# Strip rows by transfers from one product per batch in a 16-head attention, and an earlier o normalization in a causal attention

**Trace summary.** How to read it: one execution, slowest core, us unless ns; L and a number is a source line. 1 busy time by engine, 2 the same in 40 slices (tenths; PEclk the granted TensorE clock), 3 DMA queues, 4 the chain that set the end, 5 groups by cost and what they waited for, 6 DMA issues and landing times.

```text
span 1298.0 us, 22282 instructions
## 1 busy us (share of the span) xinstructions
PE 1148.4 (88%) x8240; PEld 779.4 (60%) x8272; DVE 833.3 (64%) x1900; ACT 830.2 (64%) x1849; POOL 410.7 (32%) x391
## 2 busy tenths in 40 slices
PE   5999999999999986888888888886777898998997
PEld 3455555554555533566666666665455787777996
DVE  4867677677767716777788877785576445445232
ACT  2576777766676674788888888884334454444352
POOL 2410100102010006887777877772231001001000
PEclk8999999999999998999999999999799999999999
DMA  5300000000000001111110111101300000000000
GB/s 158 107 1 17 17 1 17 1 17 1 17 17 1 1 1 33 30 28 23 31 28 22 32 29 23 30 20 40 102 25 9 1 1 1 9 1 9 1 9 9
DMA packets 33532, 29.80 MB, mean 23 GB/s; under 512 B 15204, under 2 KB 26256, under 8 KB 33040
## 3 DMA queue, kind: packets, MB, share of 16 engines
q1 hardware_dynamic: 32992, 27.78, 8.4%
q10 hardware_dynamic: 432, 0.59, 0.1%
HBM read 13.15 MB, written 1.05 MB: 11 GB/s over the span
## 4 chain that ended last, share of the span: by engine, by line
PE 66%; DVE 17%; ACT 8%; issue 5%; POOL 2%; DMA 1%; SPq 0%; POOLq 0%; ACTq 0%; DVEq 0%
PE psum L252 9%; PE psum L227 9%; PE psum L1169 8%; PE psum L236 8%; ACT b_p L771 4%; DVE a_mx L394 3%; PE psum L709 3%; PE psum L662 3%; PE psum L1158 2%; DVE b_t L832 2%; PE psum L1160 2%; PE psum L1159 2%; PE psum L615 2%; PE psum L276 2%; PE psum L693 2%
## 5 line engine op out<-in xcount | busy, mean ns | idle before, releaser
L394 DVE TENSOR_REDUCE a_mx<-psum 128x1 f32<-128x1024 f32 x256 | 304.7, 1221 | 111.5 <-PE psum L252 111.3
L342 ACT ACTIVATE a_p<-psum 128x512 f32<-128x512 f32 x512 | 269.7, 602 | 117.5 <-PE psum L236 116.7
L252 PE MATMUL psum<-a_alone,a_q 128*128 128x512 f32 x512 | 220.2, 437 | 13.2 <-DVE a_mx L394 7.8
L236 PE MATMUL psum<-a_shifted,a_alone 128*128 128x512 f32 x512 | 200.4, 397 | 1.8 <-ACT a_p L342 1.8
L252 PEld LDWEIGHTS psum<-a_alone,a_q 128*128 128x128 f32 x512 | 95.5, 189 | 141.0 <-DVE a_mx L394 81.6
L1301 ACT ACTIVATE d_h<-psum 128x512 f32<-128x512 f32 x128 | 75.9, 598 | 125.5 <-PE psum L1160 120.2
L771 ACT ACTIVATE b_p<-psum,b_mx,b_ss 128x128 f32<-128x128 f32 x256 | 113.8, 455 | 43.4 <-DVE b_mx L900 42.6
L227 PE MATMUL psum<-a_p,a_v 128*9 128x512 f32 x1024 | 133.8, 595 | 2.7 <-ACT a_oT L371 2.7
L1169 PE MATMUL psum<-d_pj,d_h 128*128 128x128 f32 x1024 | 118.5, 275 | 0.8 <-ACT d_h L1301 0.8
L1169 PEld LDWEIGHTS psum<-d_pj,d_h 128*128 128x128 f32 x1024 | 116.8, 192 | 1.9 <-issue 1.2
L236 PEld LDWEIGHTS psum<-a_shifted,a_alone 128*128 128x128 f32 x512 | 95.6, 188 | 31.0 <-ACT a_p L342 16.3
(11 more groups left out here) (195 smaller groups left out, 2289.6 us busy)
## 6 DMA issues: line engine op xcount, KB each, us to landing
b_va<-b_v SPq DMA_DIRECT2D x60, 128.0 KB, 2.3
a_alone<-a_k SPq DMA_DIRECT2D x32, 128.0 KB, 2.4
b_rot<-in_c_rot SPq DMA_DIRECT2D x2, 1024.0 KB, 7.7
d_fc_in<-in_fc_w SPq DMA_DIRECT2D x8, 256.0 KB, 2.6
d_pj<-in_proj_w SPq DMA_DIRECT2D x8, 256.0 KB, 5.0
b_wqkv<-in_wqkv SPq DMA_DIRECT2D x2, 768.0 KB
x<-in_x SPq DMA_DIRECT2D x4, 256.0 KB, 4.5
f_h<-x SPq DMA_DIRECT2D x32, 32.0 KB
```

Of the source, the lines that this page charges most:

```text
L236: mm(out, alone[u // 2 % 2][:, hh, kt * P:(kt + 1) * P], shifted[u % 2][:, :], start=True, stop=True).then_inc(a_soon, 1)
L252: done = mm(out[i], qrows[G % 3][:, q0:q0 + P], alone[G % 2][:, hh, i * BANK:(i + 1) * BANK], start=True, stop=True)
L342: act.activation(probs[t % PROBS][:, :], out, ACTF.Exp, scale=1.0 / float(DH0) ** 0.5).then_inc(a_act, 1)
L394: vec.reduce_max(mx[u % 2][:, qt, hh:hh + 1], psum[:, 2 * (k % 2):2 * (k % 2) + 2, :].rearrange("p a k -> p (a k)"), AXX).then_inc(a_dve, 1)
```

**Timings so far.**

- three runs: 1302.84 us median (1299.56 to 1304.41)
- profiled execution: 1299.74 us, span 1298.0 us
- TensorE's mean granted clock: 0.977
- busy: PE, DVE, ACT, POOL: 1148.4, 833.3, 830.2, 410.7 us
- the chain that ended last: PE 66%, DVE 17%, ACT 8%, issue 5%, POOL 2%, DMA 1%
- L276 (the groups' products): 2% of that chain

**Computes.**

```python
# stage a: 16 heads of 8
q, k, v = ((x @ W).reshape(n, s, 16, 8) for W in (Wq, Wk, Wv))
attn = softmax(einsum('nqhd,nkhd->nqkh', q, k) / sqrt(8), axis=-2)
x = layernorm(2 * x + einsum('nqkh,nkhd->nqhd', attn, v).reshape(n, s, 128) @ Wout)
# stage b: two layers of local attention with 8 heads and a gated feed-forward (not touched)
# stage c: causal attention, 2 query heads of 128, one key and value head, rope
w = softmax(where(causal, einsum('bhtk,bsk->bhts', rope(q), rope(k)) / sqrt(128), -inf))
x = layernorm(x + concat_heads(w @ v) @ Wo.T)
# stage d: 8 experts, the best 2 of each token
h = gelu(einsum('nd,edf->enf', x, fc_w)); eo = einsum('enf,efd->end', h, proj_w)
x = layernorm(x + sum_of_top2(softmax(x @ gate_w), eo))
```

**Modification.** In stage a only group 0 keeps its repeated-column product. For every other group the rows come from one product a batch with plain Wk and Wq (4 pieces of 512 columns, "all"): ACT copies a piece once rounded (`all_hi`) and once whole (`raw`), POOL subtracts (`all_lo`), and 24 transfers of 8 rows (32 KB) a group put the parts of q and k in their strips.

In stage c DVE normalizes o before the experts' additions in odd steps. Before the mixed steps (i < MIX-1), PE runs q, k, v ahead of the projection of o, and DVE the rotation ahead of the residual. ACT copies the transposed x before it exponentiates.

```diff
-        for G in range(NB * NG):
-            for i in range(4):
-                at(soon, PER * HALVES * (G - 1) + 3 + 3 * i if G else -1 + i // 3, "qk", G, i)
+        for i in range(4):
+            at(soon, -1 + i // 3, "qk", 0, i)
+            at(soon, 4 + i + i // 2, "all", 0, i)
+            at(soon, 98 + 3 * i, "all", 1, i)
...
+                    elif kind == "all":                       # TensorE
+                        b, i = use[1:]
+                        j, half = 1 - i // 2, i % 2
+                        out = open_soon(use)
+                        pe.wait_ge(ld_wall, 16 * 2)
+                        pe.wait_ge(a_act, sturn["x", b, half] + 1)
+                        mm(out, wall[:, j, :], xT[b][:, half * BANK:(half + 1) * BANK], start=True,
                            stop=True).then_inc(a_soon, 1)
...
+                        if 4 * b + i >= 2:                    # ScalarE
+                            ac.wait_ge(p_lo, 4 * b + i - 1)
+                        act.copy(all_hi[:, j, cols], out)
+                        act.copy(raw[i % 2][:, :], out).then_inc(a_act, 1)
...
+                    gps.tensor_tensor(all_lo[:, j, cols], raw[i % 2][:, :], all_hi[:, j, cols].bitcast(F32),
+                                      ALU.subtract).then_inc(p_lo, 1)
...
+        def strips(sp, G):
+            b, g = divmod(G, NG)
+            sp.wait_ge(p_zero, 4)
+            for j in (0, 1):
+                if j:
+                    sp.wait_ge(p_lo, 4 * b + 2)
+                    if G >= 2:
+                        sp.wait_ge(a_soon, sturn["s", 2 * PER * HALVES * (G - 1) - 1] + 1)
+                else:
+                    sp.wait_ge(p_lo, 4 * b + 4)
+                    if G >= 3:
+                        sp.wait_ge(a_soon, sturn["shift", HALVES * (G - 3) + HALVES - 1] + 1)
+                parts = (all_hi, all_lo, all_hi) if j else (all_hi, all_hi, all_lo)
+                for hh in range(GH):
+                    src = slice((g * GH + hh) * DH0, (g * GH + hh + 1) * DH0)
+                    for k, part in enumerate(parts):
+                        dst = slice(hh * STRIP + k * DH0, hh * STRIP + (k + 1) * DH0)
+                        if j:
+                            sync.dma_start(alone[G % 2][dst, hh, :].bitcast(F32),
+                                           part[src, j, :].bitcast(F32)).then_inc(ld_alone[G % 2], 16)
+                        else:
+                            sync.dma_start(qrows[G % 3][dst, :].bitcast(F32),
+                                           part[src, j, :].bitcast(F32)).then_inc(ld_q[G % 3], 16)
...
-                    ups(q, (0, 1))                            # TensorE, odd steps
...
+                    if i < MIX - 1:
+                        make_qkv(s + 3)
+                        gate_logits(s - 4)
+                        project_o(s - 2)
+                    else:
+                        project_o(s - 2)
+                        ups(q, (0, 1))
+                        make_qkv(s + 3)
+                        ups(q, (2, 3))
+                        gate_logits(s - 4)
...
-                if odd:                                       # VectorE
-                    experts(i - MIX - 1)
                 u = i - 2
                 if 0 <= u < NU:
...
                     own(vec.reciprocal(mb[:, 3:4], bank[1][:, HS:HS + 1]))
                     vec.tensor_scalar(oc[t % 2][:, h, :], bank[1][:, 0:HS], mb[:, 3:4], None, ALU.mult).then_inc(c_on, 1)
...
+                if odd:
+                    experts(i - MIX - 1)
+                if odd and i < MIX - 1:
+                    rotate(s + 3)
+                    residual(s - 2)
+                elif odd:
+                    residual(s - 2)
+                    rotate(s + 3)
```

More of the change, by code:

```diff
@@ L121, in program @@
         identr = rb("a_identr", [P, P], F32R)
-        wqk = rb("a_wqk", [P, 2, NG, P])
+        wqk = rb("a_wqk", [P, 2, P])
+        wall = rb("a_wall", [P, 2, D])
         aug = rb("a_aug", [P, 2, 3])
@@ L127, in program @@
         qrows = [rb(f"a_q{i}", [P, SEQ], F32R) for i in range(3)]
-        krows = [rb(f"a_k{i}", [P, SEQ], F32R) for i in range(2)]
+        krows = rb("a_k", [P, SEQ], F32R)
+        all_hi, all_lo = rb("a_hi", [P, 2, SEQ], F32R), rb("a_lo", [P, 2, SEQ], F32R)
         alone = [rb(f"a_alone{i}", [P, GH, SEQ], F32R) for i in range(2)]
@@ L188, in program @@
         a_eps, a_rstd, a_ln = sem("a_eps"), sem("a_rstd"), sem("a_ln")
-        p_half, p_fold, p_ones, p_zero, p_qk = (sem("p_half"), sem("p_fold"), sem("p_ones"), sem("p_zero"),
-                                                 sem("p_qk"))
-        ld_alone = [sem(f"ld_alone{i}") for i in range(2)]
+        p_half, p_fold, p_ones, p_zero, p_lo = (sem("p_half"), sem("p_fold"), sem("p_ones"), sem("p_zero"),
+                                                 sem("p_lo"))
+        ld_wall = sem("ld_wall")
+        ld_alone, ld_q = [sem(f"ld_alone{i}") for i in range(2)], [sem(f"ld_q{i}") for i in range(3)]
         v_own = sem("v_own")
+        alone_in, q_in = [16 * GH], [0]
+        for G in range(1, NB * NG):
+            alone_in.append((alone_in[G - 2] if G >= 2 else 16 * GH) + 16 * 3 * GH)
+            q_in.append((q_in[G - 3] if G >= 3 else 0) + 16 * 3 * GH)
         def rows_ready(eng, G, count):
             if G:
-                eng.wait_ge(p_qk, 4 * (G - 1) + count)
+                eng.wait_ge(ld_q[G % 3], q_in[G])
             else:
@@ L206, in open_soon @@
                     pe.wait_ge(a_act, k - 2)
-                    if SOON[k - 3][0:2] == ("qk", 0):
+                    if SOON[k - 3][0] == "qk":
                         pe.wait_ge(a_qk, SOON[k - 3][2] + 1)
@@ L248, in tensor_a @@
                     rows_ready(pe, G, 3 + half)
-                    pe.wait_ge(ld_alone[G % 2], 16 * GH * (G // 2 + 1))
+                    pe.wait_ge(ld_alone[G % 2], alone_in[G])
                     for i in range(HALVES):
@@ L270, in tensor_a @@
                     elif kind == "qk":
-                        G, i = use[1:]
+                        i = use[2]
                         j, half = 1 - i // 2, i % 2
@@ L274, in tensor_a @@
                         pe.wait_ge(ld_wqk, 16 * 2)
-                        pe.wait_ge(a_act, sturn["x", G // NG, half] + 1)
-                        mm(out, wqk[:, j, G % NG, :], xT[G // NG][:, half * BANK:(half + 1) * BANK], start=True,
+                        pe.wait_ge(a_act, sturn["x", 0, half] + 1)
+                        mm(out, wqk[:, j, :], xT[0][:, half * BANK:(half + 1) * BANK], start=True,
+                           stop=True).then_inc(a_soon, 1)
+                    elif kind == "all":
[5 more added lines that the diff above has]
+                        mm(out, wall[:, j, :], xT[b][:, half * BANK:(half + 1) * BANK], start=True,
                            stop=True).then_inc(a_soon, 1)
@@ L328, in scalar_a @@
             act.dma_start(ident[:, :], T["c_ident"]).then_inc(ld_ident, 16)
-            act.dma_start(wqk[:, 1, :, :], T["c_wk"]).then_inc(ld_wqk, 16)
-            act.dma_start(wqk[:, 0, :, :], T["c_wq"]).then_inc(ld_wqk, 16)
+            act.dma_start(wqk[:, 1, :], T["c_wk"]).then_inc(ld_wqk, 16)
+            act.dma_start(wqk[:, 0, :], T["c_wq"]).then_inc(ld_wqk, 16)
             ac.wait_ge(ld_ident, 16)
@@ L347, in scalar_a @@
                     elif kind == "qk":
[L348 to L351, removed]
+                        i = use[2]
+                        j = 1 - i // 2
+                        if i >= 2:
+                            ac.wait_ge(a_qk, i - 1)
                         ac.wait_ge(ld_w0, 16 * 3)
[L353 to L357, removed]
+                        act.activation(near[i % 2][:, :], out, ACTF.Identity, scale=aug[:, j, 1:2],
+                                       bias=aug[:, j, 2:3]).then_inc(a_act, 1)
+                    elif kind == "all":
+                        b, i = use[1:]
+                        j, cols = 1 - i // 2, slice(i % 2 * BANK, (i % 2 + 1) * BANK)
+                        if b:
+                            if j:
+                                ac.wait_ge(ld_alone[(NG - 2) % 2], alone_in[NG - 2])
+                                ac.wait_ge(ld_alone[(NG - 1) % 2], alone_in[NG - 1])
+                            else:
+                                for G in range(1, NG):
+                                    ac.wait_ge(ld_q[G % 3], q_in[G])
+                        if 4 * b + i >= 2:
+                            ac.wait_ge(p_lo, 4 * b + i - 1)
+                        act.copy(all_hi[:, j, cols], out)
+                        act.copy(raw[i % 2][:, :], out).then_inc(a_act, 1)
                     elif kind == "v":
@@ L382, in vector_a @@
                 dv.wait_ge(a_act, k + 1)
-                vec.scalar_tensor_tensor((qrows, krows)[j][0][:, half * BANK:(half + 1) * BANK], bank[4 + k % 3],
+                vec.scalar_tensor_tensor((qrows[0], krows)[j][:, half * BANK:(half + 1) * BANK], bank[4 + k % 3],
```

(91 more changed lines are left out.)

**Predicted.** It took TensorE to set the pace in stage a, a wait for o in the mixed steps, and latency before them. Terms 21 + 12 + 8 = 41 us off 1302.8 gave 1262 us, range 1246 to 1282.

**After the run.** New time over old: 0.971, so faster.

The kernel after took 1264.25 us (median; 1263.71 to 1264.48), the kernel before 1301.39 us over the runs beside it: a ratio of 0.971, 95% interval 0.970 to 0.973. The profiled execution took 1263.71 us, its span (first to last instruction) is 1261.9 us, and TensorE's mean granted clock is 0.973.

The account below looks back on a forecast made before the run.

Parts of the forecast that it names:

- the one for stage a: Stage a, where TensorE sets the pace: 20 products fall away at 1.05 us busy time each, 21 us off.
- the one for the mixed steps: Stage c, mixed odd steps: normalizing o first removes TensorE's 1.65 us wait in nine steps, 15 us, counted as 12.
- the third: Stage c before the mixed steps: with q/k/v ahead, 1.2 us leave the loop in about seven odd steps, 8 us.
- The cut: Mixed steps: of 15 us only 12 counted, since ScalarE's table loads and GELUs may take some back.
- these two leave the loop: Before the mixed steps: q/k/v (0.88 us) and 0.31 us until the rotation starts leave the loop, 1.2 us together.
- The feared loss: Stage a: a group's 12 k transfers, at twice 2.4 us each, stall six groups by 34 us each, about 1465 us.

**Why the prediction was right, and where it was right by luck.**

The measured 1264.25 us lies in the range of 1246 to 1282 us, 2 us from the forecast of 1262 us. That it came so close is in part luck. Of the three terms of the forecast, the one for stage a was 4.6 us too high, the one for the mixed steps 3.1 us too low, and the third was met in size (8 and 7.3 us) by another edit than the one it was put down to. Stage b, which no term was about, took 2.7 us more.

Main cause. The 36.1 us that the span lost are time taken off TensorE's path in two places, and off a chain of short steps in a third. Stage a has 20 fewer products of 512 columns, and is 16.4 us shorter: with those products put back on TensorE alone, nothing else, it was 457.6 us long again (440.0 after, 456.4 before). The mixed steps are 15.1 us shorter since o is normalized ahead of the experts' additions: with the additions first again this part took 294.1 us (278.8 after, 293.9 before), and TensorE's idle time ahead of the projection of o went from 1.8 back to 16.0 us, its value before. Ahead of the mixed steps 7.3 us went, of which 6.2 hang on ScalarE copying the transposed x before it exponentiates.

Stage a, 21 us forecast, 16.4 found. The reason held: TensorE sets the pace there, and the idle time ahead of its largest product stayed small. The price was too high. 1.05 us was the busy time of one product, but records of neighbouring matmuls overlap; two turns with a product take 3.88 to 3.93 us and two without 3.02 us, so a product holds up the turns by 0.86 to 0.91 us, and 20 of them 17 to 18 us. From the 28th maximum to the last, the stage took 399.0 us before, 382.1 after and 399.4 with the products put back alone: 16.9 and 17.3 us for 20 products. The start was 0.5 us longer after, which leaves the 16.4.

The Trainium skill states for true fp32, on the page "FP8 and Floating Point Precision", section "TensorE Precision Notes", four passes through the array. The trace agrees roughly: before, shifted scores and scores of 512 columns on rounded rows start 0.23 us apart (85.01 and 85.24 us, at a granted clock of 1.00), and by four such, as an estimate, a product would cost 0.92 us.

Mixed steps, 15 us worked out and cut to 12, 15.1 found. The wait of 1.65 us for the normalized o behind the additions was read rightly, as were the nine odd steps. The cut was the error: it feared that ScalarE's table loads and GELUs would take some back. They did not, a step is 1.6 us shorter, and 9 x 1.6 = 14.4 us. A small new wait came: ahead of an up TensorE's weight load waits up to 0.5 us for the additions, 3.6 us in seven places, but the step is 1.6 us shorter with it.

Ahead of the mixed steps, 8 us forecast, 7.3 found, from another edit. The prediction credited the order with q, k, v ahead of the projection: their 0.88 us and the 0.31 us until the rotation starts, 1.2 us together, were to leave the loop in each of seven odd steps. With that order undone on TensorE and VectorE and the rest kept, the stretch took 79.7 us, against 79.0 after: 0.7 us. Where ScalarE's copy stands late too, it took 86.3 us without the new order (before) and 85.2 us with it: 1.1 us. The step that failed is "these two leave the loop". The chain of after in an odd step shows it:

```profile
959.93 0.87 PE psum L1293 x2
960.83 0.28 ACT c_v L1391
...
961.13 0.56 DVE c_r L1504
961.69 0.53 DVE c_r L1507 x2
962.22 0.21 DVE x L1494
962.45 0.31 DVE stat L1438
...
962.78 0.19 DVE stat L1439
...
962.99 0.15 DVE stat L1440
...
963.22 0.61 DVE c_m L1518
```

TensorE runs q, k, v (L1293) after the values in either order, so they stay in the loop. The projection's 0.71 us left it, but the residual and its statistics (L1494 to L1440, 0.21 + 0.31 + 0.19 + 0.15 = 0.86 us), which used to run while q, k, v were made, now stand between the rotation and the next maximum. What did shorten the stretch is ScalarE's earlier copy of the transposed x, which the prediction had put at nothing. Behind the exponentials, the copy kept the bank of the transposed x from the next transposes until VectorE had the maximum and ScalarE was through. With the copy put back there alone, the stretch took 85.2 us, and TensorE's transposes of q and k waited for it 10.4 us in all, against 0.9 us after.

The feared loss, a group's transfers that land too late because each takes the 2.4 us of today or twice that, one after another, did not come. The 12 transfers for k of one group were issued one every 0.67 us, from 94.76 to 102.76 us, so 8 us of the 24 that there were; when each landed is not shown. The 24 smaller transfers a group never made TensorE wait in the steady part of stage a: over 40 to 600 us its scores idled 1.4 us in all, 1.3 of them for VectorE's maxima, and with the 20 products put back the part from the 28th maximum on was as long as before to 0.4 us, though its rows came by the new transfers.

What is not settled is stage b. It is the same work in all these kernels, and took 454.6 us before and 457.3 after; it took 454.5 us with the additions first, 455.7 with the order ahead of the mixed steps undone, 457.4 with the products put back and 458.7 with the late copy. The two shortest had a granted clock of 0.98 and the other four 0.97, so the 2.7 us follow no edit; that the clock makes them was not tried by itself. Nor is it settled which of the two reorderings ahead of the mixed steps, TensorE's or VectorE's, gives or takes what: they were undone together, and the kernel without them took 1261.63 us, 2.6 us less than the kernel after.

**What to carry to other kernels.**

Price a matmul that is taken away by what it adds to the period of its loop, from start to start with it and without it, not by its busy time. Where one engine's work waits behind another's result, put what the waiting engine needs first in order, and look which of the two orders leaves the same work in the loop: moving a step ahead only helps if nothing takes its place. Price every line of a diff, the smallest too: here a copy moved ahead of the exponentials was worth 6.2 to 6.6 us, and the reordering of two engines beside it 0.7 to 1.1 us.

**What the runs showed that was not expected.**

A copy of 0.27 us that stood behind exponentials which have nothing to do with it held its PSUM bank until they were through, and so cost 6.2 us over seven even steps.

TensorE's clock was lower for longer at the start: from 35 to 45 us the granted clock was 1.00 before and 0.57 after, so there mostly at the lower of its two levels of 1.2 and 2.4 GHz. In the 10 us ahead of that, TensorE was busy for 8.30 us before and 9.35 us after. These are the profiled executions, in the view of the stretches as above, before first:

```profile
35.00:45.00 10.00, 7.38 (x25) 3.82 (x25) 9.93 (x12) 2.98 (x5) 2.56 (x2) 1.00 0.37 99
```
```profile
35.00:45.00 10.00, 8.90 (x20) 5.28 (x21) 8.82 (x11) 0.59 (x1) 0.00 (x0) 0.57 0.32 45
```

It is not the change alone. The kernel after with the additions first again, and the one with the order ahead of the mixed steps undone, have the stage a of after; the clock was 1.00 there in both, behind 8.61 and 9.17 us of TensorE busy in the 10 us ahead, and stage a took 437.2 and 438.2 us, against 440.0 after. What made the clock fall in one execution and not in another is not shown. The difference lies at the start: the 28th maximum starts at 54.75 and 56.08 us in these two and at 57.89 us after, and from there to the last it is 382.1 to 382.5 us in all three. So the same stage a differs by some 3 us between executions of kernels that share it, more than the 0.7 us that the reordering of two engines was worth.
